# Attention by token tiles of all batches in a fused text and image model

**Trace summary.** One profiled execution on the slowest core, in us unless ns is written; L12 is line 12 of the kernel. 1 busy time (PEld: TensorE's weight loads), 2 busy tenths in 40 slices (PEclk: granted clock), 3 DMA queues, 4 the chain that ended last, 5 costly groups with the idle time before them and its releaser, 6 DMA issues.

```text
span 503.8 us, 9315 instructions
## 1 busy us (share of the span) xinstructions
PE 435.5 (86%) x3466; PEld 367.2 (73%) x3466; DVE 275.9 (55%) x683; ACT 198.2 (39%) x458; POOL 146.5 (29%) x158
## 2 busy tenths in 40 slices
PE   1858377988896999998799999999998999984987
PEld 1823246777774555554799999999998999974887
DVE  0632567467566788875233333333334456789886
ACT  3022015564461364564443443444341133452342
POOL 6787611000004367766000000000000032245452
PEclk9999559999897999999999999999999999987889
DMA  7950000000000000004077777777740000000002
GB/s 239 285 199 7 4 0 1 3 2 3 2 3 1 0 0 2 0 1 187 18 275 273 282 282 268 265 264 268 267 173 1 0 1 1 1 1 0 3 23 72
DMA packets 13543, 46.32 MB, mean 92 GB/s; under 512 B 3953, under 2 KB 8225, under 8 KB 9409
## 3 DMA queue, kind: packets, MB, share of 16 engines
q1 hardware_dynamic: 12128, 45.19, 25.7%
q0 software_dynamic: 1376, 0.59, 0.7%
HBM read 44.59 MB, written 1.18 MB: 91 GB/s over the span
## 4 chain that ended last, share of the span: by engine, by line
PE 65%; DVE 13%; POOL 9%; issue 6%; ACT 5%; DMA 1%; DVEq 0%; ACTq 0%
PE ps L1042 25%; PE ps L1295 14%; PE ps L1279 8%; POOL g L479 7%; PE ps L1285 5%; PE ps L1246 3%; PE ps L1208 3%; PE ps L1187 2%; PE ps L1252 2%; POOL g L475 1%; PE ps L1143 1%; DVE st L828 1%; DVE xn L846 1%; DVE xT_l L856 1%; PE ps L1263 1%
## 5 line engine op out<-in xcount | busy, mean ns | idle before, releaser
L944 DVE TENSOR_TENSOR eok<-ps,eb_s 32x192 f32 x128 | 45.3, 354 | 97.2 <-PE ps L1295 95.8
L646 ACT ACTIVATE hT<-ps,eb_s 128x128 f32<-128x128 f32 x192 | 53.0, 377 | 52.9 <-PE ps L1285 52.8
L1295 PE MATMUL ps<-ew,hT 128*128 128x192 f32 x384 | 70.7, 334 | 1.0 <-ACT hT L646 1.0
L1295 PEld LDWEIGHTS ps<-ew,hT 128*128 128x128 f32 x384 | 61.5, 190 | 4.8 <-ACT hT L646 1.2
L1279 PE MATMUL ps<-slotsT,ew 128*128 128x128 f32 x384 | 48.2, 275 | 1.8 <-DVE slotsT L933 1.8
L1279 PEld LDWEIGHTS ps<-slotsT,ew 128*128 128x128 f32 x384 | 46.9, 192 | 2.1 <-issue 2.0
L530 POOL MEMSET q_l<- 64x768 f32 x1 | 0.7, 734 | 145.2 <-DVE eok L944 145.2
L487 POOL TENSOR_TENSOR rstd<-veps,mhalf 128x3 f32<-128x3 f32 x16 | 13.8, 861 | 99.0 <-DVE veps L840 55.3
L496 POOL TENSOR_TENSOR dw<-ex,sm 128x512 f32<-128x512 f32 x24 | 24.7, 1050 | 52.0 <-DVE sm L920 52.0
L479 POOL DMA_INDIRECT g<-in_x,idx_s x32 | 34.6, 1081 | 9.8 <-issue 9.8
L1042 PE MATMUL ps<-eok,cwT 128*128 128x192 f32 x192 | 32.4, 327 | 1.7 <-DVE eok L944 1.7
(11 more groups left out here) (203 smaller groups left out, 929.0 us busy)
## 6 DMA issues: line engine op xcount, KB each, us to landing
ew<-in_ew SPq DMA_DIRECT2D x32, 1152.0 KB, 5.0
phi_s<-in_phi SPq DMA_DIRECT2D x1, 1024.0 KB, 4.9
out_tokens<-y_out SPq DMA_DIRECT2D x3, 288.0 KB, 2.3
fw_s<-in_fw SPq DMA_DIRECT2D x1, 768.0 KB, 8.2
eb_s<-in_eb SPq DMA_DIRECT2D x4, 192.0 KB, 6.5
g<-in_x,idx_s POOLq DMA_INDIRECT x42, 3.5
fw_s<-in_fw SPq DMA_DIRECT2D x1, 576.0 KB, 9.6
wa_s<-in_wa SPq DMA_DIRECT2D x1, 576.0 KB, 6.4
```

Of the source, the lines that this page charges most:

```text
L646: inst = act.activation(hT[:, j % 2, P * m:P * m + P], ps[2 * (j % 2) + m // 3][:, P * (m % 3):P * (m % 3) + P], ACT.Gelu, bias=eb1_s[:, b ...
L944: inst = dve.tensor_tensor(eok[NS * j:NS * j + NS, bass.ds(it, 1), b, :].rearrange("p k d -> p (k d)"), ps[4 + j % 2][NS * b:NS * b + NS, ...
L1295: mm = pe.matmul(ps[4 + e % 2][:, 0:D], hT[:, e % 2, P * m:P * m + P], ew2_s[e % RING][:, m, :], start=(m == 0), stop=(m == NC - 1))
```

**Timings so far.**

- time, median of 3 runs: 506.34 us (505.23 to 506.39)
- profiled execution, its own time: 505.62 us
- its span in the profile: 503.8 us
- TensorE busy: 435.5 us (86%)
- VectorE busy: 275.9 us (55%)
- ScalarE busy: 198.2 us (39%)
- GpSimd busy: 146.5 us (29%)
- DMA, read and written: 44.59 MB and 1.18 MB

**Reference program.**

```python
tok = concat([level0, interp(level1), interp(level2)]) @ Wf.T + bf     # [4, 256, 192], rows by idx0..2
h = concat([tok, txt], axis=1)                                         # [4, 384, 192]
n = layernorm(h)
q, k, v = split(n @ W_attn + b_attn)                                   # 12 heads of 16
att = where(causal, relu(q @ k.T * 16 ** -0.5), 0)
h = h + att @ v
n = l2norm(layernorm(h))
logits = n @ (scale * l2norm(phi, axis=0))                             # 32 experts of 32 slots
d_w, c_w = softmax(logits per expert), softmax(logits over all 1024)
slots = d_w.T @ n
eo = gelu(slots @ w1[e] + b1[e]) @ w2[e] + b2[e]                       # 32 experts, hidden 768
h = h + c_w @ eo
h = h + decayed_attention(layernorm(h))
h = h + ternary_ffn(layernorm(h))        # w -> clip(round(w / g), -1, 1) * g, with g = mean(|w|) + 1e-5
```

**Modification.** All work up to the routing is ordered by groups of one token tile and two or four batches (`GROUPS`): text of all batches, tile 0 of all, then tile 1 of two batches and of the other two. The gathers become steps of the list, with the power operations of the statistics between them. Scores are made per batch and per pair of key and query tile, for all 12 heads in four banks; a pair on the diagonal is drained by VectorE, any other by ScalarE. A mix takes all heads of one query tile. The sums of squares of phi are spread over the partitions by a matrix product with ones, and phi is scaled on GpSimd. The ternary weights are loaded and made while the experts run. Query, key and value tensors of all four batches are kept. Below, of the steps both versions are shown, of functions the new text.

```diff
+GROUPS = ((2, 0, NB), (0, 0, NB), (1, 0, 2), (1, 2, NB))
+PARTS = {(0, 0): (0,), (1, 0): (0, 1), (2, 0): (2,), (2, 1): (0, 1)}
...
-    def attend(b):
-
-        more = b + 1 < NB
-        return [
-            ("scores", b, 0), *([("mix", b - 1, NG - 1)] if b else []),
-            *(turn(0, b + 1) if 0 < b and more else []), *early[b],
-            ("scores", b, 1), ("mix", b, 0), *([("join", b - 1)] if b else []),
-            *([("qkv", b + 1), ("qkv_out", b + 1)] if more else []), *middle[b],
-            ("scores", b, 2), ("mix", b, 1), *([("v", b + 1)] if more else []), *late[b]]
-
-    early = [[("norm", 0, 2), ("stats", 0, 3)], [], [("norm", 1, 0)], turn(1, 0, 0)]
-    middle = [[], [("norm", 0, 3)], [("stats", 1, 1)], turn(1, 0, 1)]
-    late = [[], [("stats", 1, 0)], [], [("norm", 1, 1), ("logits", 0), ("peak", 0)]]
+    def answer(*n):
+        return [("mix", *n), ("join", *n)]
+
     attention = [
-        ("abs_sums",), ("phi_norms",), ("gamma",), ("coarse",), ("ternary",), ("fine", 0), ("own", 0), ("phi",),
-        *((kind, b, 0) for b in range(NB) for kind in ("blend", "fuse")),
-        *(("blend", b, 1) for b in range(NB)), *(("early_stats", b) for b in range(NB)), ("fine", 1), ("own", 1),
-        ("split_wa",),
-        ("fuse", 0, 1), ("stats", 0, 0), ("fuse", 1, 1), ("norm", 0, 0), ("stats", 0, 1), ("fuse", 2, 1),
-        ("turn_h", 0, 0), ("turn_l", 0, 0), ("turn", 0, 0), ("norm", 0, 1), ("fuse", 3, 1), ("qkv", 0),
-        ("qkv_out", 0), ("turn", 0, 1), ("v", 0), ("turn_h", 0, 1), ("turn_l", 0, 1), ("stats", 0, 2),
-        *attend(0), *attend(1), *attend(2), *attend(3), ("mix", 3, NG - 1), ("weigh", 0), ("stats", 1, 2),
-        ("join", 3)]
+        ("gather", 2, 0, 2), ("gather", 1, 0, 4), ("stats0", 0), ("gather", 1, 4, 8), ("gather", 0, 0, 26),
+        ("split_wa",), ("rows", 2), ("norm0", 0), ("level", 2), ("phi_squares",), ("turn0", 0), ("turn0_h", 0),
+        ("turn0_l", 0), ("fold", 2), ("phi_sums",), ("qkv", 0), ("fold_out", 2), ("qkv_out", 0), ("v", 0),
+        ("rows", 1), ("phi_root",), ("level", 1), ("pair", 0, 2, 2), ("fold", 1), ("pair", 1, 2, 2),
+        ("phi_factor",), ("fold_out", 1), ("mix", 0, 2, 0), ("pair", 2, 2, 2), ("mix", 1, 2, 0),
+        ("join", 0, 2, 0), ("pair", 3, 2, 2), ("mix", 2, 2, 0), ("join", 1, 2, 0), ("blend", 0, 0),
+        ("blend", 1, 0), ("mix", 3, 2, 0), ("join", 2, 2, 0), ("fine", 0), ("own", 0), ("join", 3, 2, 0),
+        ("fuse", 0, 0), ("fuse", 1, 0), ("stats0", 1), ("gather", 0, 26, 32), ("norm0", 1), ("turn0", 1),
+        ("turn0_h", 1), ("turn0_l", 1), ("qkv", 1), ("qkv_out", 1), ("v", 1), ("pair", 0, 0, 0),
+        ("pair", 1, 0, 0), ("mix", 0, 0, 0), ("blend", 0, 1), ("blend", 1, 1), ("fine", 1), ("own", 1),
+        ("mix", 1, 0, 0), ("fuse", 0, 1), ("stats0", 2), ("fuse", 1, 1), ("join", 0, 0, 0), ("pair", 2, 0, 0),
+        ("norm0", 2), ("stats0", 3), ("turn0", 2), ("turn0_h", 2), ("turn0_l", 2), ("norm0", 3),
+        ("mix", 2, 0, 0), ("join", 1, 0, 0), ("qkv", 2), ("turn0", 3), ("qkv_out", 2), ("turn0_h", 3),
+        ("turn0_l", 3), ("v", 2), ("pair", 3, 0, 0), ("join", 2, 0, 0), ("phi_scale",),
+        ("pair", 0, 1, 1), ("mix", 3, 0, 0), ("pair", 0, 0, 1), ("qkv", 3), ("qkv_out", 3), ("v", 3),
+        ("join", 3, 0, 0), ("pair", 0, 0, 2), ("mix", 0, 1, 0), ("pair", 0, 1, 2), ("phi_high",), ("phi_low",),
+        ("pair", 1, 1, 1), ("join", 0, 1, 0), ("mix", 0, 2, 1), ("pair", 1, 0, 1), ("join", 0, 2, 1),
+        ("pair", 1, 0, 2), ("mix", 1, 1, 0), ("stats", 1, 0), ("pair", 1, 1, 2),
+        ("pair", 2, 1, 1), ("join", 1, 1, 0), ("mix", 1, 2, 1), ("norm", 1, 0), ("pair", 2, 0, 1),
+        ("join", 1, 2, 1), ("pair", 2, 0, 2), ("mix", 2, 1, 0), ("stats", 1, 1), *turn(1, 0, 0),
+        ("pair", 2, 1, 2), ("pair", 3, 1, 1), ("join", 2, 1, 0), ("mix", 2, 2, 1), ("norm", 1, 1),
+        *turn(1, 0, 1), ("pair", 3, 0, 1), ("join", 2, 2, 1), ("pair", 3, 0, 2), ("mix", 3, 1, 0),
+        ("logits", 0), ("peak", 0), ("pair", 3, 1, 2), ("stats", 1, 2), ("join", 3, 1, 0), ("mix", 3, 2, 1),
+        ("weigh", 0), ("join", 3, 2, 1)]
...
-    moe += [("slots_out", NB - 1), ("shares", last), ("shares_out", last)]
+    moe += [("slots_out", NB - 1), ("shares", last), ("shares_out", last), ("gamma", 0), ("gamma", 1)]
...
+            [("att", [P, 4, HG, NG * P], F32), ("oT", [P, 3, NG * P], F32), ("q_s", [P, 2, NB, T], F32),
+             ("k_s", [P, NG, NB, T], F32), ("v_s", [P, NB, NT, VW], F32)],
...
+            sp.wait_ge(phi_ready, 1)
             for j in range(RING // 2):
                 load_expert(j, j)
             await_fill(sp, ("logits", NB * NT - 1, 1))
             for j in range(RING // 2, RING):
                 load_expert(j, j)
-            with sp.Fori(1, NE // RING) as it:
+            sp.dma_start(fw1_s, chunked(fw1)).then_inc(tern_in, 16)
+            for e in range(RING, 2 * RING):
+                sp.wait_ge(eo_full, e + 1 - RING)
+                load_expert(e, e - RING)
+            sp.wait_ge(tern1_done, 1)
+            sp.dma_start(fw2_s, fw2.rearrange("(c p) n -> p c n", p=P)).then_inc(tern_in, 16)
+            with sp.Fori(2, NE // RING) as it:
...
+            def do_gather(level, first, end):
+
+                for j in range(first, end):
+                    to, table, at, done = (
+                        (g0[:, j // GP, j % GP], x0, j, gathered[0][j // GP][j % GP // EARLY]) if level == 0 else
+                        (g1[:, j], x1, 32 + j, gathered[1]) if level == 1 else (g2[:, j], x2, 40 + j, gathered[2]))
+                    pool.indirect_dma_start(to.rearrange("p b f -> p (b f)"), None, table,
+                                            bass.IndirectOffsetOnAxis(ap=idx_s[:, at:at + 1], axis=0)
+                                            ).then_inc(done, 16)
+
+            def do_stats0(g):
+                t, first, end = GROUPS[g]
+                pool.wait_ge(cleared, 2)
+                pool.wait_ge(stats0_ready[g], 1)
+                pool.tensor_tensor(rstd[:, first:end, t], veps[:, first:end, t], mhalf[:, 0:end - first], ALU.pow
+                                   ).then_inc(rstd0_ready[g], 1)
 
...
+            def do_phi_scale():
+
+                pool.wait_ge(phi_factor, 1)
+                for c in range(2):
+                    pool.tensor_tensor(phi_s[:, c, :], phi_s[:, c, :], norm_sq, ALU.mult).then_inc(phi_scaled, 1)
+
+            def do_phi_low():
+                pool.wait_ge(phi_high, 1)
+                pool.tensor_tensor(phi_l, phi_s, raw(phi_h[:, :, :]), ALU.subtract).then_inc(phi_ready, 1)
 
...
+                p = await_fill(act, ("qkv", g, 2))
+                for n in range(2):
+                    inst = act.activation(k_s[:, n, some, at], tokens_of(p, every), ACT.Identity,
+                                          bias=shared_bias_c[:, n:n + 1], scale=which_c[:, n:n + 1])
+                drained(inst, ("qkv", g, 2))
+
+            def do_pair(b, kt, qt):
+                if kt == qt:
+                    return
+                for i in range(HG):
+                    job = ("pair", b, kt, qt, i)
+                    p = await_fill(act, job)
+                    drained(act.activation(att[:, slot(b, kt, qt), i, :], p[:, 0:NG * P], ACT.Relu,
+                                           scale=float(HS) ** -0.5), job)
+
+            def do_mix(*n):
+                p = await_fill(act, ("mix", *n))
+                k = mixes.index(n)
+                if k >= 3:
+                    await_fill(act, ("join", *mixes[k - 3]))
+                drained(act.copy(oT[:, k % 3, :], p[:, 0:NG * P]), ("mix", *n))
...
+            def abs_sum(n):
+
+                dve.wait_ge(tern_in, 16 * (n + 1))
+                if n == 0:
+                    link(dve.tensor_reduce(gsum[:, 0:2], fw1_s, AX.X, ALU.add, apply_absolute_value=True))
+                    settle()
+                    inst = dve.scalar_tensor_tensor(out=gsum[:, 0:1], in0=gsum[:, 1:2], scalar=0.5, in1=gsum[:, 0:1],
+                                                    op0=ALU.mult, op1=ALU.add)
+                else:
+                    inst = dve.tensor_reduce(gsum[:, 2:3], fw2_s, AX.XY, ALU.add, apply_absolute_value=True)
+                inst.then_inc(abs_sums, 1)
+
+            def ternary(n):
+
+                job, one, (w, to) = ("gamma", n), slice(n, n + 1), ((fw1_s, tern1), (fw2_s, tern2))[n]
+                p = await_fill(dve, job)
+                drained(dve.tensor_scalar(gamma[:, one], p[:, 0:1], 1.0 / (D * HID), TQ_EPS, ALU.mult, ALU.add), job)
+                await_drain(dve, job)
+                link(dve.tensor_scalar(half[:, one], gamma[:, one], 0.5, None, ALU.mult))
+                link(dve.tensor_scalar(nhalf[:, one], gamma[:, one], -0.5, None, ALU.mult))
                 settle()
+                link(dve.tensor_scalar(to[:, :, :], w, nhalf[:, one], None, ALU.is_lt))
                 settle()
```

(202 more changed lines are left out.)

503 lines of the change are left out of this document (196 added, 307 removed).

**Estimate beforehand.** The order of work was taken to bind, not an engine: token projections wait for 42 gathers on GpSimd. Gains of 20 and 9 us less 4 us of costs made 25 us, giving 481 us, 469 to 493 us in 8 of 10 cases.

**Effect.** The kernel now needs 0.57% more time.

The changed kernel took 508.51 us, the median of 14 runs (505.49 to 511.84), against 505.91 us before (503.87 to 506.39, 14 runs). The ratio is 1.0057 with a 95% interval of 1.0040 to 1.0073: slower by about 0.6%, where 481 us was forecast. The profiled execution took 506.75 us, with a span of 504.9 us.

The account below looks back on a forecast made before the run.

Parts of the forecast that it names:

- Moving the text tile under the gathers: Attention: text projections (14 us) and 4 of 24 score pairs (6.6 us) run during the gathers, winning 20 us.
- tile 0's early part: Tile 0's gathers end about 20 us before the last, so part of its work runs early, winning 9 us.
- gives nothing: Phi and the ternary weights were already made beside the gathers, so removing them from there was to gain nothing.
- The power operations and a further stop among the gathers: On GpSimd, two power operations and one more stop among the gathers were to cost about 1.5 us.
- Score pairs in series, each drained by one engine: Attention: 20 remaining pairs at 3.7 us each make 74 us, about 524 us in all; slower by over 0.3%: chance 0.05.
- The expert stage: TensorE busy 132.24 of 135 us; two more loads and some VectorE work were to cost 0 to 2 us.
- The size of the moved projections: All projections of attention were estimated at about 42 us, the text tile being a third, 14 us.

**Why the prediction was wrong.**

The main cause of the measured outcome: the norm of phi, which the kernel before made beside the gathers, off the chain of waits, now stands in the lists of TensorE, ScalarE and VectorE among the steps of the text tile, and the later steps of those lists wait behind it. With the norm left out the kernel took 490.66 us against 508.51 us, so the norm costs 17.9 us of the 27.5 us between the forecast 481 us and the measured time.

- Moving the text tile under the gathers was forecast to win 20 us and tile 0's early part 9 us. The work from TensorE's first step for tile 1 (the transposes of its level-0 rows) to the first routing logits did shrink from 88.2 to 57.2 us, by 31 us. That is near the forecast 29 us, but it is no proof of it: with the norm left out and tile 1's fusion put ahead of tile 0's projections, the same step came 13 us earlier and the logits 2 us later than with the norm alone left out, so this stretch measures the order as well as the work.
- That moved work would be free was the step that failed. The forecast said that 20 us "move under the gathers", as if the time there were empty, and that taking phi from beside the gathers "gives nothing". Phi was not taken away but put among the steps of the text tile, and its cost there was put at nothing: 8.08 us of sums on TensorE ahead of the text projections, a table load of 1.28 us and a root on ScalarE, a reciprocal of 6.55 us and a factor of some 3 us on VectorE. They hold up text scores, tile 0 and tile 1. Tile 1's first step came at 92.69 us instead of 61.16 us, and at 77.13 us with the norm left out, so the norm makes 15.6 us of this delay of 31.5 us; the other half goes with the work of the text tile and of tile 0 that now stands ahead of that step. The Trainium skill, "Trainium Architecture — The Big Picture", section "Inside one NeuronCore", says that each engine runs its own stream of instructions and meets the others only through semaphores. The trace agrees: VectorE drained no text scores until its reciprocal had ended at 48.6 us, though those scores were begun at 44.5 us.
- The place is what costs most, not the new form. With the old sums per column in the same place tile 0's first step came at 62.90 us against 63.22 us, and the kernel took 507.18 us. With the new form moved behind tile 0's normalization it took 500.37 us, 8 us less for the same instructions.
- The power operations and a further stop among the gathers were forecast at about 1.5 us. GpSimd waited 22.3 us there, but with the last gathers ahead of that stop tile 1's first step came at 92.67 us, the same. The stop cost nothing, because TensorE was not ready for those rows.
- Score pairs in series, each drained by one engine, were named as the way to a slower end, at 524 us (the terms given make 528: 74 and 27 us in place of the 79 us from 73 to 152 us, on top of 506 us). They are a small loss: drained by two engines the kernel took 504.49 us, 4 us less.
- The expert stage was forecast to cost 0 to 2 us more. From 240 to 375 us TensorE is busy for 132.52 us, against 132.24 us before: it agrees.
- Between 490.66 us and the forecast 481 us about 10 us are missing even without the norm, and their cause stays open. With the drains split too the kernel took 487.64 us and with TensorE's waits filled 488.74 us, but both intervals overlap that of the run without the norm alone; tile 1's fusion ahead of tile 0's projections gave 490.97 us. The forecast took its durations from a stretch with a mean granted clock of 0.95 (73 to 152 us before), and the work now stands between 36 and 84 us, where the mean is 0.68; filling the waits lifted the clock only in part, so its price was not measured. Waits between dependent steps of a tile (one of 4.9 us from fusion to transposes) are a likely part, but that was only argued. The size of the moved projections is not it: the forecast put all of them at 42 us, five times its rows make 44 us, and the trace from 73 to 152 us has 40.5 us, which changes a third of them by under 1 us.

**What to carry to other kernels.**

Time under a long transfer is a stretch of in-order lists, not an empty box: when work is moved into it, go through each engine's list and add up what already stands there or is moved there with it. Ask of every step that no one needs soon (here the factor of phi, first used by GpSimd at 104 us for logits that begin at 149.9 us) whether a step that someone does need stands behind it. A long idle stretch of an engine, like GpSimd's 22 us, says nothing by itself; what it feeds has to be waiting.

**What was not expected of the hardware.**

- VectorE's reciprocal of 128x1024 values took 6.55 us, where the product of the same size in the factor took 1.21 us, 5.4 times as long. The Trainium skill, "VectorE: DVE Perf Modes", section "Walkthrough: the 8-slice pipeline in each mode", says that the reciprocal is an iterative division with a repeat count of 8. It gives no time for it; the measured factor is 5.4.
- The changed kernel's runs spread over 6.4 us (505.49 to 511.84 us), those of the kernel before over 2.5 us. Two profiles with tile 1's first step at the same time, 92.69 us in the changed kernel and 92.67 us with the gathers moved ahead, reached the first logits at 149.88 and 155.04 us; the granted clock from 80 to 120 us was 0.93 and then 0.83 in the first and 0.76 and then 0.67 in the second. TensorE was busy for 15 to 16 of each 20 us there, with short waits between. Why the clock differed stays open.
- The granted clock of a row does not by itself give the speed of what ran in it. In the changed kernel the rows give 1.00 up to 36 us; yet the text projections of 128x512 followed each other every 0.43 us until 35 us and every 0.23 us after it. The sums of phi took 8.08 us where the rows give 1.00 and, moved behind tile 0's normalization, 8.01 us where they give 0.50.
